# Gathering graph edges in six parts instead of five, with each part's tables read early

## The diff under test

The parts are (40, 50, 70, 80, 80, 80) columns instead of (40, 60, 100, 100, 100): 200 groups and 344 pairs. A second half of a part's last group that holds no edge isn't gathered, which makes 395 indirect DMAs. The ten-column one-hot blocks of the next part come every second pair from the part's start, and its table two pairs after the last of them, instead of nine pairs before the part's end; counts, order, slots and pair numbers of the part after next follow the table. The masked running counts are written transposed, so that the slot sum reads contiguous data; the count's one-hot compares elements in pairs. The bias is added on GpSimd tile by tile between the normalisations instead of in one operation behind them. The edge weights and the packed constants are loaded first on ScalarE's queue. Experts' weights are loaded at every second group of the last part. Code for making weight tiles on VectorE, which was never used, is dropped.

```diff
-PARTS = (40, 60, 100, 100, 100)
+PARTS = (40, 50, 70, 80, 80, 80)
...
+LAST_HALF = [2 - (EP * n <= (2 * g - 1) * P) for n, g in zip(PARTS, GROUPS)]
...
+PLACE_LATE = 3
 KV_FIRST, KV_EVERY = J0[1] + 4, 8
-FOLD = J0[PN - 1] + 8
+FOLD = KV_FIRST + KV_EVERY * NT + 6
...
 def show_steps(k):
-    n = PARTS[k + 1] // HB
-    return {2 + q * (PAIRS[k] - 14) // n: q for q in range(n)}
+    return {2 * q: q for q in range(PARTS[k + 1] // HB)}
+
+def table_step(k):
+    return 2 * (PARTS[k + 1] // HB) + 2
...
@@ sync
-                    for x in range(NE) if k == PN - 1 else ():
-                        if W1_FIRST + x * (GROUPS[k] - 1 - W1_FIRST) // (NE - 1) != g:
-                            continue
+                    if k == PN - 1 and g % 2 == 0 and 2 <= g <= 2 * NE:
+                        x = g // 2 - 1
...
@@ gpsimd
-            G.tensor_tensor(m.Y[:, :, :], m.Y[:, :, :], bias[:, :].unsqueeze(1).to_broadcast([P, NT, D]),
-                            ALU.add).then_inc(s["bias_added"], 1)
+            for t in range(2 * TB, NT):
+                normalise(t)
+                add_bias(t - 2 * TB)
+            for t in range(NT - 2 * TB, NT):
+                add_bias(t)
...
-                    for h in range(2):
+                    for h in halves(k, g):
                         G.indirect_dma_start(m.fetched[:, g_all % RING, h, :], None, m.h_table,
...
@@ scalar
+            act.dma_start(ew_i.bitcast(F32)[e, :], m.ew.rearrange("(p t) -> p t", p=EP)).then_inc(s["edges"], 16)
+            act.dma_start(packed.bitcast(F32), m.consts[:, K_END:K_END + H_END // 2]).then_inc(s["packed"], 16)
             act.dma_start(m.C[:, :], m.consts[:, 0:K_END]).then_inc(s["consts"], 16)
-            act.dma_start(packed.bitcast(F32), m.consts[:, K_END:K_END + H_END // 2]).then_inc(s["packed"], 16)
...
@@ tensor
-                    if j - 1 in shows and place(k + 1, shows[j - 1]):
+                    if j - PLACE_LATE in shows and place(k + 1, shows[j - PLACE_LATE]):
                         close_places(k + 1)
...
@@ vector
-                V.tensor_tensor(hot, bucket[e, edges_of(k)].unsqueeze(1).to_broadcast([EP, NT, n]), iota_b[e, :, 0:n],
-                                ALU.is_equal).then_inc(s["counted"], 1)
+                V.tensor_tensor(hot.rearrange("p b (q r) -> p b q r", r=2),
+                                in_pairs(bucket[e, edges_of(k)]).unsqueeze(1).to_broadcast(twos),
+                                iota2[e, 0:NT, :].unsqueeze(2).to_broadcast(twos), ALU.is_equal).then_inc(s["counted"], 1)
...
-                c.link(V.tensor_tensor(run, run, hot, ALU.mult))
+                by_slot = chosen_slot[e, 0:NT * n].rearrange("p (t b) -> p b t", b=NT)
+                c.link(V.tensor_tensor(by_slot, run, hot, ALU.mult))
...
-                c.link(V.tensor_reduce(slot[e, 0:n], run.rearrange("p b t -> p t b"), AX_X, ALU.add))
+                by_slot = chosen_slot[e, 0:NT * n].rearrange("p (t b) -> p t b", b=NT)
+                c.link(V.tensor_reduce(slot[e, 0:n], by_slot, AX_X, ALU.add))
...
-                    if k + 1 < PN and j == PAIRS[k] - 9:
+                    if k + 1 < PN and j == table_step(k):
                         read_table(k + 1)
                     if k + 2 < PN:
-                        if j == 4:
+                        if j == table_step(k) + 2:
                             count_part(k + 2)
-                        if j == 9:
+                        if j == table_step(k) + 8:
                             order_part(k + 2)
-                        if j == 14:
+                        if j == table_step(k) + 10:
                             slots_of(k + 2)
-                        if j == 20:
+                        if j == table_step(k) + 12:
                             pair_numbers(k + 2)
-                        if j == 26:
+                        if j == table_step(k) + 18:
                             keep_rows(k + 2)
```

More of the change, by code:

```diff
@@ L61 @@
 NMAX = max(PARTS)
-H_TRI, H_ONE, H_ROW, H_BKT = 0, P, 2 * P, 2 * P + 512
-H_END = H_BKT + NT * NMAX
+H_TRI, H_ONE, H_ROW, H_END = 0, P, 2 * P, 2 * P + 512
 def packed_table():
@@ L71, in packed_table @@
     h[:, H_ROW:H_ROW + 512] = np.repeat(np.arange(256), 2)
-    h[:, H_BKT:H_END] = np.repeat(np.arange(NT), NMAX)
     top = (h.view(np.uint32) >> 16).astype(np.uint16)
@@ L210, with halves @@
 BACK = 8
+PLACE_LATE = 3
 KV_FIRST, KV_EVERY = J0[1] + 4, 8
-FOLD = J0[PN - 1] + 8
+FOLD = KV_FIRST + KV_EVERY * NT + 6
 MIX_FIRST, MIX_EVERY = FOLD + 12, 2
[L214 to L224, removed]
+assert MIX_FIRST + MIX_EVERY * (NT - 1) + 3 < JT
+def halves(k, g):
+    return range(LAST_HALF[k] if g == GROUPS[k] - 1 else 2)
+LANDINGS = [list(itertools.accumulate(len(halves(k, g)) for k in range(PN) for g in range(GROUPS[k]) if (G0[k] + g) % RING == r))
+            for r in range(RING)]
 def show_steps(k):
-    n = PARTS[k + 1] // HB
-    return {2 + q * (PAIRS[k] - 14) // n: q for q in range(n)}
+    return {2 * q: q for q in range(PARTS[k + 1] // HB)}
+def table_step(k):
+    return 2 * (PARTS[k + 1] // HB) + 2
 def tile_at(J, first, every):
@@ L252, in edge_stage @@
         fold = Arena(m.W1, NE * DC * FF, a.at)
-        running = a.cut([NT * NMAX])
+        running, chosen_slot = a.cut([NT * NMAX]), a.cut([NT * NMAX])
         st6, mv, rstd, shift = a.cut([NT, 6]), a.cut([NT, 2]), a.cut([NT]), a.cut([NT])
@@ L260, in edge_stage @@
         iota2 = packed[:, H_ROW:H_ROW + 512].rearrange("p (a b) -> p a b", b=2)
-        iota_b = packed[:, H_BKT:H_END].rearrange("p (b t) -> p b t", b=NT)
         code_bits = code.bitcast(mybir.dt.int16).rearrange("p (f t) -> p f t", f=4)
@@ L283, in edge_stage @@
                  "h_ready counted summed quad_ready quad_psum tabled shown placed closed table index_ready link act_link bias_link bias_added "
-                 "arrived free paired added spread_act spread_dve prepared prep_read kv_psum squared reduced kv_rooted kv_ready "
+                 "arrived free paired added spread_made prepared prep_read kv_psum squared reduced kv_rooted kv_ready "
                  "kv_used kv_folded mixed_psum mixed_ready weff_psum weff_ready mix_psum mix_added w1_in")
@@ L299, in _ @@
         def _(sp):
-            for to, of in ((src_i, m.src), (dst_i, m.dst), (ew_i.bitcast(F32), m.ew)):
+            for to, of in ((src_i, m.src), (dst_i, m.dst)):
                 sp.dma_start(to[e, :], of.rearrange("(p t) -> p t", p=EP)).then_inc(s["edges"], 16)
@@ L316, in _ @@
                     G = G0[k] + g
-                    sp.wait_ge(landed[G % RING], 32 * (G // RING + 1))
+                    sp.wait_ge(landed[G % RING], 16 * LANDINGS[G % RING][G // RING])
                     sp.sem_inc(s["arrived"], 1)
@@ L325, in _ @@
                         sp.sem_inc(s["free"], 1)
-                    for x in range(NE) if k == PN - 1 else ():
-                        if W1_FIRST + x * (GROUPS[k] - 1 - W1_FIRST) // (NE - 1) != g:
-                            continue
+                    if k == PN - 1 and g % 2 == 0 and 2 <= g <= 2 * NE:
+                        x = g // 2 - 1
                         if x == 0:
                             sp.wait_ge(s["weff_ready"], 1)
-                            sp.wait_ge(s["bias_added"], 1)
+                            sp.wait_ge(s["bias_added"], NT)
                         sp.dma_start(m.w1_sb[:, x, :, :], m.w1[x].rearrange("(c p) f -> p c f", p=P)).then_inc(s["w1_in"], 16)
@@ L337, in _, with normalise @@
             G = nc.gpsimd
-            for t in range(NT):
+            def normalise(t):
                 if t % TB == 0:
@@ L344, in _, with add_bias @@
                                 ALU.add).then_inc(s["xn_ready"], 1)
+            def add_bias(t):
+                pool.wait_ge(s["xn_ready"], t + 1)
+                G.tensor_tensor(m.Y[:, t, :], m.Y[:, t, :], bias[:, :], ALU.add).then_inc(s["bias_added"], 1)
+            for t in range(2 * TB):
+                normalise(t)
             pool.wait_ge(s["w_loaded"], w_total)
@@ L349, in _ @@
             pool.wait_ge(s["bias_link"], 2)
-            pool.wait_ge(s["xn_ready"], NT)
-            G.tensor_tensor(m.Y[:, :, :], m.Y[:, :, :], bias[:, :].unsqueeze(1).to_broadcast([P, NT, D]),
-                            ALU.add).then_inc(s["bias_added"], 1)
+            for t in range(2 * TB, NT):
+                normalise(t)
+                add_bias(t - 2 * TB)
+            for t in range(NT - 2 * TB, NT):
+                add_bias(t)
             for k in range(TB):
@@ L368, in _ @@
             A = nc.scalar
-            c = Chain(act, s["act_link"])
+            act.dma_start(ew_i.bitcast(F32)[e, :], m.ew.rearrange("(p t) -> p t", p=EP)).then_inc(s["edges"], 16)
+            act.dma_start(packed.bitcast(F32), m.consts[:, K_END:K_END + H_END // 2]).then_inc(s["packed"], 16)
             act.dma_start(m.C[:, :], m.consts[:, 0:K_END]).then_inc(s["consts"], 16)
-            act.dma_start(packed.bitcast(F32), m.consts[:, K_END:K_END + H_END // 2]).then_inc(s["packed"], 16)
```

(51 more changed lines are left out.)

## The program it belongs to

```python
xn = _layernorm(x)
h = xn @ weight_l
agg = jax.ops.segment_sum(edge_weight[:, None] * h[dst], src, num_segments=N)   # edge_row=src, edge_col=dst
x = x + (agg + bias_l + xn @ weight_r + bias_r) + linear_attention(xn)
x = x + moe_ffn(_layernorm(x))          # 16 experts, 2 per node
```

## Where the time went without the edit

| | before |
|---|---|
| time, median of 3 runs | 1121.55 us (1119.41 to 1123.85) |
| profiled execution: time, span | 1121.06 us, 1118.8 us |
| first and last gather issued (L363) | 75.4 us, 691.4 us |
| busy over the span: PE, ACT, DVE, POOL | 891.2, 685.3, 610.1, 572.2 us |
| groups, pairs, indirect DMAs | 197, 317, 394 |

### Profiler output for the unedited kernel

How to read it: one execution, slowest core, us unless ns; L and a number is a source line. 1 busy time by engine, 2 the same in 40 slices (tenths; PEclk the granted TensorE clock), 3 DMA queues, 4 the chain that set the end, 5 groups by cost and what they waited for, 6 DMA issues and landing times. The chain is left out here.

```text
span 1118.8 us, 22140 instructions
## 1 busy us (share of the span) xinstructions
PE 891.2 (80%) x5038; PEld 726.8 (65%) x5039; DVE 610.1 (55%) x1477; ACT 685.3 (61%) x1933; POOL 572.2 (51%) x527
## 2 busy tenths in 40 slices
PE   0954787778967989989889888660599999999795
PEld 0743575556746767767667666550599999999453
DVE  4898877786688756666644333673122222222275
ACT  0627479456946879878799984650355555555342
POOL 0588707872487774777777775177500000000573
PEclk9978799899999999999998999555699999999798
DMA  8432202231223332333333566934122222221353
GB/s 256 146 109 72 86 14 71 77 99 39 62 72 100 100 104 61 101 100 96 97 103 104 163 229 207 313 138 163 53 72 70 70 70 70 70 70 61 91 159 110
DMA packets 75159, 118.84 MB, mean 106 GB/s; under 512 B 12881, under 2 KB 54914, under 8 KB 75074
## 3 DMA queue, kind: packets, MB, share of 16 engines
q0 software_dynamic: 23712, 64.78, 19.2%
q1 hardware_dynamic: 39186, 41.29, 11.2%
q10 hardware_dynamic: 12176, 11.77, 3.3%
HBM read 90.87 MB, written 26.92 MB: 105 GB/s over the span
## 5 line engine op out<-in xcount | busy, mean ns | idle before, releaser
L363 POOL DMA_INDIRECT w_all<-h_table,w_all x394 | 427.0, 1084 | 193.0 <-issue 105.4
L584 PE MATMUL bank<-w_all,spread 128*128 x1268 | 320.0, 399 | 59.4 <-DVE nodes L777 41.6
L584 PEld LDWEIGHTS bank<-w_all,spread 128*128 128x128 f32 x1268 | 242.5, 198 | 121.5 <-issue 89.1
L421 ACT ACTIVATE spread<-constants,w_all 128x128 f32<-128x128 f32 x634 | 216.6, 389 | 108.3 <-PE bank L584 108.0
L425 ACT ACTIVATE spread<-spread,w_all 128x128 f32<-128x128 f32 x634 | 273.8, 479 | 0.0
L777 DVE TENSOR_TENSOR nodes<-nodes,bank 128x256 f32 x317 | 133.0, 420 | 198.3 <-PE bank L584 174.8
L1410 POOL DMA_INDIRECT w_all<-expert_out,fetch_row x50 | 47.8, 956 | 248.5 <-issue 247.6
L1249 ACT COPY w_now<-w_all 128x1024 f32 x64 | 66.9, 1046 | 127.2 <-PE bank L1316 70.1
L1316 PEld LDWEIGHTS bank<-tile_zT,w_now 128*128 128x128 f32 x1024 | 126.0, 194 | 3.2
L1316 PE MATMUL bank<-tile_zT,w_now 128*128 128x128 f32 x1024 | 126.3, 277 | 0.0
L490 PE MATMUL bank<-column_codes,onehot_row 125*128 125x268 bf16 (+2 forms) x800 | 96.6, 275 | 36.2 <-DVE column_codes L732 36.2
(11 more groups left out here) (223 smaller groups left out, 991.4 us busy)
## 6 DMA issues: line engine op xcount, KB each, us to landing
w_all<-in_L_ffn_w_dram SPq DMA_DIRECT2D x32, 512.0 KB, 5.4
tile_z<-routed_z SPq DMA_DIRECT2D x64, 128.0 KB, 2.0
expert_out<-tile_y ACTq DMA_DIRECT2D x64, 128.0 KB, 1.7
h_table<-w_all SPq DMA_DIRECT2D x25, 256.0 KB, 2.1
w_all<-h_table,w_all POOLq DMA_INDIRECT x394, 2.8
out_dram<-w_all SPq DMA_DIRECT2D x24, 128.0 KB, 1.9
nodes<-in_x_dram SPq DMA_DIRECT2D x4, 640.0 KB, 17.3
routed_z<-zeros SPq DMA_DIRECT2D x17, 128.0 KB, 1.7
```

The costliest lines, as they stand in the source:

```text
L363: G.indirect_dma_start(m.fetched[:, g_all % RING, h, :], None, m.h_table, bass.IndirectOffsetOnAxis(ap=index[:, k % 2, g, h:h + 1], axis=0 ...
L421: A.activation(spread[:, J % RSP, h, :], m.iota[:, 0:P], ACT.Square, scale=-1.0, bias=pairs[:, k % 2, 0, h, j:j + 1]).then_inc(s["act_link ...
L584: last = T.matmul(pair_tile[J % 3], spread[:, J % RSP, h, :], m.fetched[:, bass.ds(at, 1), h, :].rearrange("p a d -> p (a d)"), start=(h = ...
```

## Forecast, written ahead of the run

The prediction took GpSimd's gathers to bound their stretch from the third part on; 70 us off for waits, 42 and some 15 on for pairs and crowding, a gain of about 13, gave 1108 us, between 1075 and 1145.

## Timing with the edit

Change in run time: +0.50%.

| | before | after |
|---|---|---|
| time, median | 1122.24 us | 1129.18 us |
| ratio to before, 95% interval | | 1.0050 (1.0034 to 1.0067) |
| profiled span | 1118.8 us | 1128.8 us |
| first, last gather | 75.4, 691.4 us | 68.5, 695.5 us |
| first addition, end of the last | 99.7, 698.6 us | 94.7, 708.0 us |

The change made the kernel slower by 0.5%, little but clear of the noise. The 10.0 us between the two spans lie before the last addition (9.4 us); what follows takes 420 us in both. The additions start 5 us earlier, but 344 pairs take 613.3 us where 317 took 598.9.

The account below looks back on a forecast made before the run.

Parts of the forecast that it names:

- 70 us off for the waits: At first gathers of parts 1 to 3, GpSimd's waits for a part's index: about 70 us can go with earlier tables.
- The extra pairs: On ScalarE over the gathers' stretch: 27 more pairs at 1.55 us each, 42 us more.
- The crowding: At the parts' starts, one-hot blocks every second pair hold VectorE: some 15 us put on, up to 65 at full price.

## Review

### Why the prediction was wrong

The prediction took 70 us off for waits and put 42 on for more pairs and 15 for crowding, a gain of 13 us. The kernel lost 7 us instead (1122.2 to 1129.2). The main cause is a wait that the new order makes: VectorE reads the next part's table before TensorE has finished it. With that read four pairs later the kernel took 1121.3 us, level with before.

**The step that failed: "70 us off for the waits".** The prediction took GpSimd's idle time before three parts' first gathers (28.5, 30.0 and 11.2 us) for time on the path, since it said that GpSimd bounds the kernel from the third part on. It does so only in the last part. The waits went, as forecast, and GpSimd then idled 96.9 us for ring slots. With half of the gathers of the kernel before left out, its first four parts took 486.7 us instead of 485.1; only the last part, where no blocks, counts and slots lie between the pairs, fell from 113.8 to 92.6 us. With six parts and the late tables kept, gathers waited 74.4 us for the index and the kernel took 1119.1 us, 10 us less than with early tables. The trace of before said so already: the waits that it puts down to the arrival of gathered rows sum to 12.1 us of TensorE's time, nearly all of it in the last part, from 584.8 to 698.6 us:

```profile
PE bank L584 <- SPq L318: 11.4, 10, 2.2
```

So about 11 of the 70 us were there to gain. The ring's lead, 16 groups of two gathers at 1.25 us or 40 us, covers the earlier gaps: a gap in the gathers isn't a gap in the pairs.

The Trainium skill, in "Perfetto Trace Analysis", section "What 'DMA-bound' means", describes a kernel bound on issuing DMAs as one whose issuing engine's track is solid DMA slices. Part 3 of before fits that (101.6 us busy and 0.30 us of issue before each of 99 gathers, in 132.9 us), and yet it took 136.1 us with half of the gathers, 132.9 with all: the measurement decides, and the lead of the ring is what the description leaves out.

**The extra pairs: oversized.** 42 us were put on for 27 more pairs at ScalarE's 1.55 us. With six parts in the old order the pairs took 603.2 us against 598.9, 4.3 us more, net of the other alterations. In the last part of the changed kernel ScalarE, full, makes a pair in 1.27 us (81.3 us for 64), and elsewhere it is seldom what the pairs wait for: TensorE waited 23.8 us for weight tiles and 55.6 us for additions. The blocks of smaller parts are also narrower. That 1129 us lies between the forecast's 1075 and 1145 is luck: two terms of opposite sign, both far too large, cancel in part.

**The crowding: rightly seen, but its costliest piece was another.** The prediction put on some 15 us because a one-hot block behind every second addition holds VectorE. Two pairs per block did take about 5 us. But narrower additions (46 us less work on VectorE) gained only 11 us, and spreading the blocks to every fourth pair 12. Most of these 12 us are the wait that the new order makes: the next part's table is read two pairs after its last one-hot block, VectorE reaches that point before TensorE has multiplied that block, and in its program order no addition can go past it. VectorE stood 21.3 us there, and TensorE, with three PSUM tiles, stood behind it. With the table read four pairs later, which also lets a count of the part after next go ahead of it, the wait was 6.2 us and the kernel took 1121.3 us: 8 us less than the changed kernel, where 7 had been lost (ratio to before 0.9994, 0.9981 to 1.0008, against 1.0050, 1.0034 to 1.0067).

**What the prediction had no term for: TensorE's clock.** Each time that the granted clock fell between 95 and 708 us, TensorE was waiting or had just waited; the longest waits are for additions behind VectorE's counting. At the lower level, 1.2 GHz, eight matmuls took 3.78 us instead of 2.05. By an estimate from the granted clock of each part (twice the share that is missing, times the part's length) the lower level lasted 74 us of the pairs after the change, 50 before it, 62 with the table read later and 42 with six parts in the old order. About half of what the later table gave back in the two profiles is TensorE's shorter busy time (4.9 of 10.6 us). Stand and clock weren't separated.

**What was gained.** 5 us at the start, and in the last part 11.3 us with five parts and early tables (113.8 to 102.5), which is about what TensorE had waited there for gathered rows. The parts before it took this back.

**Open.** With that wait gone, parts 1 to 3 still take 1.9 to 2.1 us a pair in every order tried with six parts, with TensorE at 82 to 88% and VectorE at 69 to 75%. Less work on either gained only a fifth to a quarter of what was removed. Which of the waits between the two holds them there was not settled. A candidate that no run tested is the counting: in the changed kernel eight waits of 2.6 to 6.7 us, 37.2 of TensorE's 55.6 us for additions, fall while VectorE runs or masks the counts of the part after next.

### What to carry to other kernels

Before an idle gap of a producer is counted as a gain, look for the consumer's waits on its data: a ring with a lead of 40 us hides gaps of 30, as long as the producer catches up again. And in an in-order stream, place a read of another engine's result where that engine has surely finished: reading earlier than needed puts the wait in front of everything behind it.

### What the runs showed of the hardware

Writing the masked counts transposed, so that the slot sum reads them in order, moved the cost and didn't lower it. The strided multiplication and the sum after the change, each over 125x2000 elements:

```profile
L682 DVE TENSOR_TENSOR w_all<-w_all 125x2000 f32<-125x2000 f32 x3 | 11.6, 3865 | 0.1
L687 DVE TENSOR_REDUCE slot<-w_all 125x80 f32<-125x2000 f32 x3 | 6.7, 2229 | 0.0
```

And the sum over a strided input, and the multiplication in order, of before:

```profile
L677 DVE TENSOR_REDUCE slot<-w_all 125x100 f32<-125x2500 f32 x3 | 13.8, 4610 | 0.0
L672 DVE TENSOR_TENSOR w_all<-w_all 125x2500 f32<-125x2500 f32 x3 | 8.3, 2765 | 0.1
```

An element costs 1.93 ns written with a step of 100 bytes and 1.11 ns in order, 1.84 ns read with a step of 400 bytes and 1.11 ns in order; multiplication and sum together 3.0 ns either way. The Trainium skill, "SBUF — State Buffer", in "Door 1: The DMA port swizzle", speaks of 16-byte lines whose crossing costs extra; these rows agree in direction.

Gathers are stretched by VectorE: after the change 35 of 395 took over 1.5 us instead of 0.95, 50 us more in all, each while VectorE ran a block's row one-hot, a scan, or one of the two large operations of the sort. One such pair:

```profile
440.56 4.33 DVE L666 TENSOR_TENSOR_SCAN w_all<-w_all 125x2000 f32<-125x2000 bf16 x1
...
441.65 3.99 POOL L373 DMA_INDIRECT w_all<-h_table,w_all  x1 [0.30 <-issue]
```

The same page of the Trainium skill, in "SBUF: two separate sides", says that a VectorE instruction with two SBUF inputs and a GpSimd instruction that reads SBUF exclude each other. The trace shows one side of that: 34 of the 35 gathers end 0.7 to 0.8 us behind such a VectorE operation, while four begun during the sum over the slots, which has one input, took 0.94 to 0.95 us. VectorE's own time doesn't lengthen: a gather was under way from 440.38 to 441.35 us, and the scan begun at 440.56 took 4.33 us like the others of its size. No run shows what these stretched gathers cost; the ring was ahead.
